# Splitting the size scan of the mixing matrices and moving sums and differences ahead of the scale

**Trace summary.** How to read it: one execution, slowest core, us unless ns; L and a number is a source line. 1 busy time by engine, 2 the same in 40 slices (tenths; PEclk the granted TensorE clock), 3 DMA queues, 4 the chain that set the end, 5 groups by cost and what they waited for, 6 DMA issues and landing times. The chain is left out here.

```text
span 1266.0 us, 38466 instructions
## 1 busy us (share of the span) xinstructions
PE 1167.3 (92%) x16784; PEld 883.4 (70%) x16784; DVE 763.4 (60%) x1434; ACT 629.9 (50%) x1223; POOL 246.5 (19%) x260
## 2 busy tenths in 40 slices
PE   8999998998888898989879999999999999988776
PEld 6333336877777787778667778777877889976564
DVE  3994115766765686777645556556565665566672
ACT  2997773433677554545444443444344434442361
POOL 4200001760498522222231000000100000003000
PEclk9579998999999999999989999999999999999998
DMA  5910000000000022121127300000000000042002
GB/s 116 126 20 1 1 1 2 5 2 2 2 2 2 21 63 52 48 56 40 25 62 173 73 2 2 10 10 2 2 10 11 2 2 2 2 79 57 1 1 67
DMA packets 63652, 36.52 MB, mean 29 GB/s; under 512 B 31325, under 2 KB 62109, under 8 KB 63485
## 3 DMA queue, kind: packets, MB, share of 16 engines
q1 hardware_dynamic: 63101, 32.99, 12.7%
q10 hardware_dynamic: 384, 1.07, 0.4%
HBM read 22.38 MB, written 2.21 MB: 19 GB/s over the span
## 5 line engine op out<-in xcount | busy, mean ns | idle before, releaser
L1272 PE MATMUL sp_y<-hankel,sp_ut 128*64 128x256 f16 (+1 forms) x1536 | 139.1, 274 | 0.0
L1268 PE MATMUL sp_y<-hankel,sp_late 128*64 128x256 f16 (+1 forms) x1024 | 111.5, 275 | 2.4 <-DMA sp_late<-sp_ut 2.4
L1422 DVE TENSOR_TENSOR sp_sums_lo<-sp_y,sp_sums_hi 128x512 bf16<-128x512 f32 x128 | 85.2, 687 | 43.4 <-ACT sp_sums_hi L1386 43.1
L1256 PE MATMUL sp_y<-hankel,sp_ut 128*64 128x512 f16 x768 | 110.0, 378 | 0.0
L1256 PE MATMUL sp_y<-hankel_sum,sp_ut 128*64 128x512 f16 x768 | 109.9, 378 | 0.0
L1272 PEld LDWEIGHTS sp_y<-hankel,sp_ut 128*64 128x64 f16 x1536 | 97.3, 110 | 0.3
L1386 ACT CAST sp_sums_hi<-sp_y 128x512 f16<-128x512 f32 x128 | 71.7, 586 | 49.8 <-PE sp_y L1272 48.9
L1395 ACT CAST sp_sums_hi<-sp_whole 128x512 f16<-128x512 f32 x64 | 42.5, 664 | 101.9 <-DVE sp_whole L1428 101.9
L1268 PEld LDWEIGHTS sp_y<-hankel,sp_late 128*64 128x64 f16 x1024 | 72.6, 110 | 29.5 <-DMA sp_late<-sp_ut 2.9
L1337 PE MATMUL sp_o<-sp_sums_hi,mix 128*64 128x128 f16 (+2 forms) x1024 | 87.9, 272 | 1.0 <-DVE sp_sums_lo L1431 1.0
L1428 DVE TENSOR_TENSOR sp_whole<-sp_y,sp_shared 128x512 f32<-128x512 f32 x64 | 44.2, 691 | 71.5 <-PE sp_y L1272 71.5
(11 more groups left out here) (404 smaller groups left out, 2819.6 us busy)
## 6 DMA issues: line engine op xcount, KB each, us to landing
hankel<-phi_rows SPq DMA_DIRECT2D x32, 160.0 KB, 3.1
hankel_sum<-phi_rows SPq DMA_DIRECT2D x32, 128.2 KB, 3.2
win_xt<-normed SPq DMA_DIRECT2D x64, 56.0 KB, 2.4
ex_w<-in_L_ffn_weight SPq DMA_DIRECT2D x1, 2080.0 KB
m_plus<-in_L_ffn_M_phi_plus SPq DMA_DIRECT2D x2, 1024.0 KB, 13.6
m_minus<-in_L_ffn_M_phi_minus SPq DMA_DIRECT2D x2, 1024.0 KB, 16.1
sp_late<-sp_ut SPq DMA_DIRECT2D x32, 64.0 KB, 2.1
out<-x SPq DMA_DIRECT2D x8, 256.0 KB, 3.8
```

What stands on the lines that cost most here:

```text
L1256: mm = nc.tensor.matmul(out[HALF[a], :, :], ut[g % 2][:, hu, b, s, a, :], table[:, hf, 2 * j:2 * j + 2, lo + 1 - a:lo + 1 - a + SPAN], sta ...
L1268: nc.tensor.matmul(out[HALF[a], :, 0:P + a], late[g % 2][:, piece, b, s, a, :], m.hankel[:, 0, some, 1 - a:CORNER], start=opens and piece ...
L1272: mm = nc.tensor.matmul(out[HALF[a], :, P + a:SPAN], ut[g % 2][:, hu, b, s, a, :], m.hankel[:, hf, some, CORNER:CORNER + P - a], start=Fal ...
L1422: nc.vector.tensor_tensor(summed(sums_lo, b, r), by_parity(y_ps[r]), summed(sums_hi, b, r), ALU.subtract).then_inc(y_c[r], 1)
```

**Starting point.**

| what | before |
|---|---|
| median of 3 executions | 1265.12 us (1259.53 to 1268.35) |
| the profiled execution | 1267.82 us, its span in the trace 1266.0 us |
| granted TensorE clock, mean | 0.967 of full speed |
| PE busy | 1167.3 us (92%) |
| DVE busy | 763.4 us (60%) |
| ACT busy | 629.9 us (50%) |
| POOL busy | 246.5 us (19%) |
| the horizontal recurrence in the trace | about 306.5 to 409 us |

**Reference program.**

```python
# second layer: a recurrence along the columns of the image, forward, then backward
def step(carry, x):
    new = x + jax.nn.relu(_conv1d(carry, w, b))     # 9 taps, 64 channels
    return (new, new)
...
out = _pass_fwd(out, w_r, b_r, axis=3)
out = _pass_bwd(out, w_l, b_l, axis=3)

# fourth layer (spectral): the mixing matrices, 4 scales x 16 filters x 64 x 64
out = jnp.einsum('btkd,k,kde->bte', U_plus, s, Mpp)
out = out + jnp.einsum('btkd,k,kde->bte', U_minus, s, Mpm)
```

**Modification.** The scan for the largest magnitude now reads half a matrix (128x512) in a step and takes 16 steps; it goes scale by scale (both halves of the plus matrix, both halves of the minus matrix). The steps that turn the maxima into the scale come 8 later. GpSimd forms the difference of each pair ahead of the scale, and the sum in place once the four maxima of the pair are there; the differences go to one scratch matrix and then to the minus matrix of the scale before. Behind the scale it multiplies sum and difference by it and splits them. The constants are SCALES = 4, FILTERS = 16, C = 64, P = 128.

```diff
@@ -2210,14 +2210,15 @@
 
 class MixPieces:
 
+    READS = 4 * SCALES
 
     def __init__(self, nc, m, ctx):
         sb, pb, sem = open_pools(nc, ctx)
         self.nc, self.m = nc, m
-        self.sizes = sb("mix_sizes", [P, 2 * SCALES])
+        self.sizes = sb("mix_sizes", [P, self.READS])
         self.col, self.cell, self.ones = sb("mix_col", [P, 1]), sb("mix_cell", [1, 1]), sb("mix_ones", [1, P])
         self.scale = sb("mix_up", [P, 1])
-        self.table = [sb(f"mix_table{k}", [P, FILTERS * C]) for k in range(2)]
+        self.apart = sb("mix_apart", [P, FILTERS * C])
         self.row_ps, self.bound_ps = pb("mix_row_ps", [1, P]), pb("mix_bound_ps", [P, 1])
         self.edge_ok = sem("mp_edge_tokens")
         (self.ones_ok, self.size_ok, self.col_ok, self.row_ok, self.cell_ok, self.bound_ok, self.down_ok, self.scale_ok, self.made) = (sem("mp_" + n) for n in (
@@ -2240,29 +2241,30 @@
 
     def vector(self, dve, n):
         nc, m = self.nc, self.m
-        if 1 <= n <= 2 * SCALES:
-            k = n - 1
-            nc.vector.tensor_reduce(self.sizes[:, k:k + 1], (m.plus, m.minus)[k // SCALES][:, k % SCALES, :], axis=AX.X, op=ALU.max,
-                                    apply_absolute_value=True).then_inc(self.size_ok, 1)
-        if n == 9:
-            dve.wait_ge(self.size_ok, 2 * SCALES)
+        first = self.READS + 1
+        if n < first:
+            i, mats, half = (n - 1) // 4, (m.plus, m.minus)[(n - 1) // 2 % 2], (n - 1) % 2
+            some = slice(half * FILTERS * C // 2, (half + 1) * FILTERS * C // 2)
+            nc.vector.tensor_reduce(self.sizes[:, n - 1:n], mats[:, i, some], axis=AX.X, op=ALU.max, apply_absolute_value=True).then_inc(self.size_ok, 1)
+        if n == first:
+            dve.wait_ge(self.size_ok, self.READS)
             nc.vector.tensor_reduce(self.col[:, :], self.sizes[:, :], axis=AX.X, op=ALU.max).then_inc(self.col_ok, 1)
-        if n == 11:
+        if n == first + 2:
             dve.wait_ge(self.row_ok, 1)
             nc.vector.tensor_reduce(self.cell[:, :], self.row_ps[:, :], axis=AX.X, op=ALU.max).then_inc(self.cell_ok, 1)
-        if n == 13:
+        if n == first + 4:
             dve.wait_ge(self.bound_ok, 1)
             nc.vector.tensor_scalar(m.mix_down[:, :], self.bound_ps[:, :], 1.0 / MIX_SIZE, TINY, ALU.mult, ALU.max).then_inc(self.down_ok, 1)
-        if n == 14:
+        if n == first + 5:
             dve.wait_ge(self.down_ok, 1)
             nc.vector.reciprocal(self.scale[:, :], m.mix_down[:, :]).then_inc(self.scale_ok, 1)
 
     def tensor(self, pe, n):
         nc, m = self.nc, self.m
-        if n == 10:
+        if n == self.READS + 2:
             pe.wait_ge(self.col_ok, 1)
             nc.tensor.matmul(self.row_ps[:, :], self.col[:, :], m.ident[:, :], start=True, stop=True).then_inc(self.row_ok, 1)
-        if n == 12:
+        if n == self.READS + 4:
             pe.wait_ge(self.cell_ok, 1)
             pe.wait_ge(self.ones_ok, 1)
             nc.tensor.matmul(self.bound_ps[:, :], self.ones[:, :], self.cell[:, :], start=True, stop=True).then_inc(self.bound_ok, 1)
@@ -2275,15 +2277,18 @@
             ins_.then_inc(self.made, 1)
             pool.wait_ge(self.made, done[0])
 
+        differences = [self.apart[:, :]] + [m.minus[:, i, :] for i in range(SCALES - 1)]
+        for i in range(SCALES):
+            link(nc.gpsimd.tensor_tensor(differences[i], m.plus[:, i, :], m.minus[:, i, :], ALU.subtract))
+            pool.wait_ge(self.size_ok, 4 * (i + 1))
+            link(nc.gpsimd.tensor_tensor(m.plus[:, i, :], m.plus[:, i, :], m.minus[:, i, :], ALU.add))
         pool.wait_ge(self.scale_ok, 1)
         ar = m.ar[:, :, :].rearrange("p i k -> p (i k)")
         link(nc.gpsimd.tensor_scalar(ar, ar, self.scale[:, 0:1], None, ALU.mult))
         for i in range(SCALES):
-            for mats in (m.plus, m.minus):
-                link(nc.gpsimd.tensor_scalar(mats[:, i, :], mats[:, i, :], self.scale[:, 0:1], None, ALU.mult))
-            for par, op in ((0, ALU.add), (1, ALU.subtract)):
-                whole = self.table[par][:, :].rearrange("p (k e) -> p k e", e=C)
-                link(nc.gpsimd.tensor_tensor(self.table[par][:, :], m.plus[:, i, :], m.minus[:, i, :], op))
+            for par, raw in ((0, m.plus[:, i, :]), (1, differences[i])):
+                whole = raw.rearrange("p (k e) -> p k e", e=C)
+                link(nc.gpsimd.tensor_scalar(raw, raw, self.scale[:, 0:1], None, ALU.mult))
                 link(nc.gpsimd.tensor_copy(m.mix_hi[:, :, i, par, :], whole))
                 link(nc.gpsimd.tensor_tensor(m.mix_lo[:, :, i, par, :], whole, m.mix_hi[:, :, i, par, :], ALU.subtract))
 
```

**After the run.** The edit hardly moved the run time (-0.38%).

| what | before | after |
|---|---|---|
| median of 20 executions each | 1264.55 us | 1260.9 us |
| ratio after/before | | 0.9962, 95% interval 0.9944 to 0.9981 |
| the profiled execution's span | 1266.0 us | 1261.9 us |
| granted TensorE clock, mean | 0.967 | 0.977 |

The kernel is 0.4% faster (0.2% to 0.6%), that is 4.8 us of 1264.55 by the ratio, between 2.4 and 7.1 us; the two medians differ by 3.65 us. One of the 20 executions before took 2759.22 us, in a slower state; the ratio leaves it out. The first part of the page of the changed kernel says nothing about where: the busy times are within some us of those before.

A forecast was written before the change was run, and what follows sets the result against it. The prediction took VectorE as the bound in eight full-scan steps and GpSimd as ending the stage. Shorter steps (3.3 us) plus the earlier stage end (0.5 us) gave 1265.1 - 3.8 = 1261.3 us, range 1256 to 1266 us.

The forecast's parts named there:

- Full scans cost 0.47 us a step: In the recurrence's eight steps with a full scan, VectorE is the bound: 1.97 us a step, 0.47 us more each.
- A half scan just about fits, with at most 0.5 us of overrun in all: A 128x512 reduction, 0.69 us with about 0.1 us overlapped, fits VectorE's idle 0.56 us; sixteen steps of 1.50 to 1.55 us.
- Seven steps give back 3.3 us; the first is bound by TensorE either way and gives none: In the recurrence, seven steps save 0.47 us each, 3.3 us; the first, bound by TensorE, saves nothing.
- The scale comes 8.7 us later, and GpSimd still ends some 10 us earlier: Scale 8.7 us later, but 18.8 us of GpSimd sums and differences move ahead of it; GpSimd ends some 10 us earlier.
- TensorE ends the stage instead of GpSimd, 0.5 us: At the stage's end, TensorE's last matmuls (407.35 us) replace GpSimd's last copy (407.87 us) as the end, worth 0.5 us.
- The strongest way to the other side: GpSimd's additions stretch VectorE's reductions to about 1.2 us; sixteen steps of 1.97 us, 3.8 us more, 1269 us; over 1% slower: 0.03.
- The sum of 3.8 us: Whole stage: 0.5 us from its end plus 3.3 us from shorter steps, 3.8 us shorter, nothing behind it changed.
- the forecast total: Whole kernel: 1265.1 - 3.8 = 1261.3 us, 0.3% less, range 1256 to 1266 us.

**Why the prediction was right.**

Main cause: in a step of the recurrence that is bound by TensorE and the waits between the engines (1.50 us), VectorE had 0.56 us to spare, and a scan of 128x1024 (1.21 us) made it the bound at 1.97 us. A scan of 128x512 takes 0.67 us and leaves the step at 1.504 us. It fits into 0.56 us because its record overlaps those of its neighbours, by 0.08 us in front and, where VectorE is the bound, by 0.08 us behind: it costs VectorE about 0.5 us. From step 1 to the end of the last step the chain shrank from 94.24 to 90.80 us, by 3.44 us. GpSimd's new order doesn't shorten that chain; it stops GpSimd from ending the stage. That gave 0.56 us itself and is what lets the halving count.

- *Full scans cost 0.47 us a step.* Right: with the scans back at full width and GpSimd's new order kept, the chain took 94.24 us again, as before; with sixteen full scans it took 98.00 us.
- *A half scan just about fits, with at most 0.5 us of overrun in all.* It fits with no overrun: 1.504 us a step in fifteen of the sixteen steps. With scans of 640 columns the steps took 1.577 us, so the edge is near; half a matrix leaves about 0.06 us (an estimate).
- *Seven steps give back 3.3 us; the first is bound by TensorE either way and gives none.* The seven did, but the reading of the first was wrong. With a full scan VectorE bounds the first step too: it took 2.12 us before, with TensorE at its lower clock level (granted clock 0.50 from 310.0 to 311.4 us) and VectorE never idle in front of step 2, and 2.11 us with the order of GpSimd's work changed alone, at full granted clock. With a half scan TensorE's clock counts: the first step took 1.97 us after the change at the lower level (0.50 from 308 to 310 us), with VectorE waiting 0.32 us for TensorE, and 1.63 us with the half scans alone at full granted clock, without such a wait. So the first step gave back 0.15 us here, 7 x 0.47 + 0.15 = 3.44 us, as measured. This is the term that was sized too small. Between the two traces in which step 1 had the full granted clock the chain differs by more, 94.24 - 90.47 = 3.77 us.
- *The scale comes 8.7 us later, and GpSimd still ends some 10 us earlier.* Right: GpSimd's first operation behind the scale started 8.62 us later from the stage's start (36.93 against 28.31 us), and its last ended 10.81 us earlier (90.54 against 101.35 us).
- *TensorE ends the stage instead of GpSimd, 0.5 us.* Right: 0.56 us, and GpSimd had 8 us of idle time at the end. Without this part, with the half scans alone, the stage took 110.33 us against 102.63 us, and the kernel was 1.22% slower (0.63% to 1.8%).
- *The strongest way to the other side: GpSimd's additions beside the scans stretch them.* It didn't happen. In the changed kernel the reductions took 0.674 to 0.675 us in all sixteen cases, whether an addition of 2.36 us ran beside them (such as at 315.14 us) or GpSimd was idle. The view of that tile (ns min/median/max, first and last start in us):

```profile
L2248 DVE TENSOR_REDUCE mix_sizes<-m_plus x8: 674/674/675, 309.5 to 329.4; 128x1 f32<-128x512 f32 x8
L2248 DVE TENSOR_REDUCE mix_sizes<-m_minus x8: 674/674/675, 312.8 to 332.4; 128x1 f32<-128x512 f32 x8
```

The Trainium skill ("SBUF — State Buffer", "Who interferes with whom") has `tensor_reduce` on this chip among the VectorE operations that never contend with GpSimd. The trace agrees: the spread over the sixteen is 1 ns. By that rule the rival could have been given less weight.

The sum of 3.8 us became 3.98 us in the stage. The interval of the timed gain, 4.8 us (2.4 to 7.1), holds both. That the forecast total, 1261.3 us, lies 0.4 us from the measured 1260.9 us is in part luck, as single executions of one kernel differ by 12 us; and the range of 1256 to 1266 us holds the time before (1264.55 us) too. What bears the mechanism out is the lengths inside the stage, not the total.

**What to carry to other kernels.**

Side work on an engine in a chain of dependent steps is free up to that engine's idle time in one step and costs its full excess above it; so cut it into pieces that fit and spread them over more steps, and keep some slack, here 0.06 us of 0.56 us. Spreading makes its result later, so look at who consumes it: here the consumer was already the last engine to finish, and the halving alone made the stage 7.70 us longer. Work that commutes with the late value (sums and differences ahead of a common scale) can move into the consumer's idle time ahead of it. A gain of 0.3% lies below the spread of single executions (here 12 us for one kernel), but lengths taken inside the stage resolve it: the chain with eight full scans measured 94.24 us in two traces of different kernels. Compare such lengths at the same granted clock, though: the chain with sixteen half scans took 90.80 us in one trace and 90.47 us in another, since the first step met TensorE at a different level.

**What the runs showed of the hardware.**

- A long idle stretch cost twice. With the half scans alone TensorE waited 14.00 us for GpSimd, and then worked 6.07 instead of 3.81 us on the same 32 matmuls. Idle stretches of 1.24 to 1.80 us at the same place in the other five traces left the granted clock at 1.00.
- Whether the granted clock falls in the stage's first microseconds differs between executions, though TensorE's code there is the same. Before the change it was 1.00 from 306.5 to 308.1 us and 0.51 from there to 310.0 us, with no idle stretch of TensorE there longer than the 1.65 us in front of the stage's first matmul; with the half scans alone it stayed at 1.00. The difference shows in the times: with the half scans alone the first VectorE operation of step 1 came 2.74 us after the stage's start, and with GpSimd's new order alone, where the matmuls ahead of it took 0.23 us, 2.75 us; before the change, where they took 0.30 us, it came after 3.47 us, and after the change after 3.49 us. That is 0.7 us that no edit made. In three of six traces it stayed at 1.00, and these are the three that reached the stage earliest (299.1 to 300.3 us against 305.0 to 306.5 us); why is open.
- The time to reach the stage, all of it code that was never touched, lay between 299.1 and 306.5 us in six traces. That is wider than the whole gain.
- On GpSimd a multiplication of one 128x1024 f32 tile by a scalar of each partition takes 2.84 us, and a sum of two such tiles 2.35 us: the form with one tensor input is the slower one.
